# Norm with feed-forward: the step's least value from PSUM, the variance finished on GpSimd, and GpSimd's product first in its step

## The diff under test

The step's lower bound 1e-12 becomes a tile of constants, `least`, in a free part of the PSUM bank pair `spare`, and the step becomes a scalar_tensor_tensor that reads it, for `fq` and `nq` both. VectorE's variance ends with the aggregate; GpSimd's `rsqrt` takes the two small instructions that made `ve` and `away`. In GpSimd's list the product moves ahead of the swish.

```diff
+class QuantLeast(Quant):
     def dve_step(self, dve, t):
         u = t.slot
         dve.wait_ge(self.am, done(t))
+        dve.scalar_tensor_tensor(self.step[:, u], self.amax[:, u], 1 / 6, self.least[:, 0:self.blocks + 1],
+                                 ALU.mult, ALU.max).then_inc(self.st, 1)
+
+class QuantApart(QuantLeast):
+    def dve_step(self, dve, t):
         dve.wait_ge(self.xq, free(t))
-        dve.tensor_scalar(self.step[:, u], self.amax[:, u], 1 / 6, 1e-12, ALU.mult, ALU.max).then_inc(self.st, 1)
+        super().dve_step(dve, t)
...
-        nq = Quant(ph, "nq", U * D, 1.0, work=[ps[:, 7, :]],
+        nq = QuantLeast(ph, "nq", U * D, 1.0, work=[ps[:, 7, :]],
...
+        least = spare[:, at[-1] + 64:at[-1] + 128]
+        fq.least = nq.least = least
...
+            dve.memset(least, 1e-12).then_inc(s_least, 1)
+            dve.wait_ge(s_least, 1)
...
             def variance(p):
                 dve.wait_ge(s_stats, U * p.n + U + LAG)
+                dve.wait_ge(s_shift, free(p))
                 through(dve, s_pass)
                 for k in range(U):
                     ins = dve.bn_aggr(mv[:, p.slot, k], stats[:, p.slot, k])
                 ins.then_inc(s_mv, 1)
-                dve.wait_ge(s_mv, done(p))
-                dve.wait_ge(s_shift, free(p))
-                dve.tensor_scalar(away[:, p.slot], mv[:, p.slot, :, 0], -1.0, None, ALU.mult)
-                dve.tensor_scalar(ve[:, p.slot], mv[:, p.slot, :, 1], EPS_LN, None, ALU.add).then_inc(s_ve, 1)
...
             def rsqrt(p):
+                pool.wait_ge(s_mv, done(p))
+                through(pool, s_pass)
+                pool.tensor_scalar(ve[:, p.slot], mv[:, p.slot, :, 1], EPS_LN, None, ALU.add).then_inc(s_ve, 1)
+                pool.tensor_scalar(away[:, p.slot], mv[:, p.slot, :, 0], -1.0, None, ALU.mult).then_inc(s_away, 1)
                 pool.wait_ge(s_ve, done(p))
                 pool.wait_ge(s_xn, free(p))
                 pool.tensor_tensor(rstd[:, p.slot], ve[:, p.slot], mhalf[:, 0:U], ALU.pow).then_inc(s_rstd, 1)
                 pool.wait_ge(s_rstd, done(p))
+                pool.wait_ge(s_away, done(p))
                 pool.tensor_tensor(shift[:, p.slot], away[:, p.slot], rstd[:, p.slot], ALU.mult).then_inc(s_shift, 1)
...
-            pipeline(pool, TILES, [(K + 1, swish),
+            pipeline(pool, TILES, [(K + 4, lambda t: fq.pool_value(pool, t)),
+                                   (K + 1, swish),
                                    (2, even(rsqrt)),
-                                   (K + 4, lambda t: fq.pool_value(pool, t)),
                                    (5, even(part_lo)),
                                    (8, even(quantised_lo)),
```

More of the change, by code:

```diff
@@ L372, in shaped @@
         return v
-class QuantApart(Quant):
+class QuantLeast(Quant):
     def dve_step(self, dve, t):
@@ L543, in phase_norm_ffn @@
         s_up, s_th, s_h = ([ph.sem(f"{n}{k}") for k in range(2)] for n in ("up", "th", "h"))
-        s_upc, s_down, s_g, s_const, s_whi, s_wlo = ph.sems("upc down g const whi wlo")
+        s_upc, s_down, s_g, s_const, s_whi, s_wlo, s_least, s_away = ph.sems("upc down g const whi wlo least away")
         s_stage = [ph.sem(f"stage{n}") for n in range(len(jobs))]
@@ L668, in _ @@
         def _(dve):
-            prime(dve, s_stats, s_mv, s_ve, s_h[1])
+            prime(dve, s_stats, s_mv, s_h[1])
             fq.prime_dve(dve)
             nq.prime_dve(dve)
+            dve.memset(least, 1e-12).then_inc(s_least, 1)
+            dve.wait_ge(s_least, 1)
             def statistics(t):
@@ L729, in _ @@
         def _(pool):
-            prime(pool, s_rstd, s_shift, s_lo, s_h[0])
+            prime(pool, s_ve, s_away, s_rstd, s_shift, s_lo, s_h[0])
             fq.prime_low(pool)
```

## The computation

```python
def fp4_quant_dequant(x):                      # blocks of 16
    scale = max(max|xb| / 6, 1e-12)
    xn = xb / scale
    idx = searchsorted(_MID, |xn|)
    return _GRID[idx] * sign(xn) * scale

xn = (x - mean) / sqrt(var + 1e-5)
gate = fp4(xn) @ fp4(w_gate).T                 # 256 -> 704
y    = fp4(xn) @ fp4(w_up).T
h    = silu(gate) * y
g    = silu(fp4(h) @ fp4(w_down).T)            # 704 -> 256
```

## Where the time went without the edit

| | |
|---|---|
| median of 3 runs | 1916.29 us (1914.02 to 1916.92) |
| the profiled execution, its own time | 1917.14 us |
| its span in the trace | 1915.3 us |
| VectorE busy over the span | 1473.2 us (77%) |
| TensorE, ScalarE, GpSimd busy | 1390.9, 1199.0, 1205.7 us |
| first and last start of line 389 (one per tile) | 974.2 and 1468.3 us |
| first and last start of line 687 (one per pair) | 938.1 and 1380.6 us |
| line 313 in 1100 to 1300 us (one per pair) | 167 ns |

### Its profile

One profiled execution on the slowest core, in us unless ns is written; L12 is line 12 of the kernel. 1 busy time (PEld: TensorE's weight loads), 2 busy tenths in 40 slices (PEclk: granted clock), 3 DMA queues, 4 the chain that ended last, 5 costly groups with the idle time before them and its releaser, 6 DMA issues. The chain is left out here.

```text
span 1915.3 us, 63179 instructions
## 1 busy us (share of the span) xinstructions
PE 1390.9 (73%) x21895; PEld 953.8 (50%) x21896; DVE 1473.2 (77%) x3767; ACT 1199.0 (63%) x3126; POOL 1205.7 (63%) x1248
## 2 busy tenths in 40 slices
PE   3469999798897355455266777766787689998857
PEld 3435555465564244344134444444455466666646
DVE  7877777665564798888489999999995578888848
ACT  8638888656665687888245454555453467777746
POOL 6658777633333887765246666666675477777747
PEclk9999999999999777777589999999999999999969
DMA  8537767789996576665424444444444112222229
GB/s 260 189 121 194 194 190 195 174 186 201 214 219 184 168 195 181 163 165 154 108 63 95 95 95 93 89 89 94 89 82 92 48 48 52 51 53 49 54 75 291
DMA packets 495361, 256.33 MB, mean 134 GB/s; under 512 B 359358, under 2 KB 484865, under 8 KB 494721
## 3 DMA queue, kind: packets, MB, share of 16 engines
q1 hardware_dynamic: 482658, 219.11, 47.2%
q0 software_dynamic: 12576, 35.67, 6.1%
HBM read 79.52 MB, written 73.44 MB: 80 GB/s over the span
## 5 line engine op out<-in xcount | busy, mean ns | idle before, releaser
L213 PE MATMUL ps<-all_late,l_xq_T 128*128 128x352 f16 x1536 | 256.9, 320 | 121.7 <-DVE ffn_h L697 93.3
L213 PEld LDWEIGHTS ps<-all_late,l_xq_T 128*128 (+1 forms) x1536 | 148.5, 100 | 216.3 <-DVE ffn_h L697 113.8
L213 PE MATMUL ps<-l0moe_W,all_xT_all 128*128 128x16 f16 (+2 forms) x1152 | 190.6, 312 | 38.5 <-ACT all_xT_all L889 22.3
L1421 POOL TENSOR_TENSOR all_late<-experts_se,all_mhalf 128x4 f32<-128x4 f32 (+1 forms) x77 | 76.5, 994 | 160.0 <-DVE experts_se L1530 153.8
L608 PE MATMUL ps<-all_late,ffn_hT 128*128 128x256 f16 x1088 | 132.3, 276 | 58.6 <-ACT l_xq_T L655 57.5
L396 ACT ACTIVATE ffn_fq_big<-ps 128x704 bf16<-128x704 f32 x64 | 48.5, 757 | 191.3 <-DVE ps L389 191.3
L754 POOL TENSOR_TENSOR ffn_h<-ffn_th,ffn_up 128x352 f32<-128x352 f32 x64 | 59.6, 931 | 164.7 <-DVE ps L389 164.7
L2274 POOL TENSOR_TENSOR all_late<-ret_pm,all_late 128x512 f16<-128x512 f32 x128 | 145.7, 1160 | 19.3 <-ACT all_late L2180 19.3
L608 PEld LDWEIGHTS ps<-all_late,ffn_hT 128*128 128x128 f16 x1088 | 102.7, 99 | 92.8 <-ACT l_xq_T L655 61.8
L213 PEld LDWEIGHTS ps<-l0moe_W,all_xT_all 128*128 128x128 f16 x1152 | 84.0, 100 | 120.5 <-ACT all_xT_all L889 26.0
L213 PE MATMUL ps<-moe_E,experts_gT 128*128 x864 | 119.1, 279 | 15.8 <-DMA experts_gT<-slots_dram 11.5
(11 more groups left out here) (296 smaller groups left out, 4689.3 us busy)
## 6 DMA issues: line engine op xcount, KB each, us to landing
rows_dram<-all_late SPq DMA_DIRECT2D x72, 256.0 KB, 2.5
ret_v<-ret_vpad SPq DMA_DIRECT2D x256, 64.0 KB
front_xin<-x SPq DMA_DIRECT2D x16, 512.0 KB, 4.3
x_dram<-front_x SPq DMA_DIRECT2D x16, 512.0 KB, 5.0
all_late<-x_dram SPq DMA_DIRECT2D x64, 128.0 KB
z_dram<-all_late SPq DMA_DIRECT2D x64, 128.0 KB
both_zin<-z_dram SPq DMA_DIRECT2D x16, 512.0 KB, 4.5
both_xin<-x SPq DMA_DIRECT2D x16, 512.0 KB, 4.1
```

The source lines that it names most:

```text
L213: mm = pe.matmul(out, lhs[a], rhs[b], start=first and n == 0, stop=last and n == 2, skip_group_check=True)
L1421: pool.tensor_tensor(rows[:, n % 4, which, :, 0], se[:, u, which], power[:, which], ALU.pow).then_inc(s_time, 1)
```

## On the chip

Change in run time: -3.2%.

The changed kernel takes 1853.74 us (median of 4 runs, 1850.50 to 1856.31) against 1916.06 us: ratio 0.9675, 95% interval 0.9657 to 0.9693, or 62.3 us less. The forecast was 1842 us, 74 us less.

A forecast was written before the change was run, and what follows sets the result against it. VectorE was taken to bound the stage; 3.7 us a pair, 1.85 a tile, of which 1.45 collected over 50 full tiles gives 72 us, plus 2 for head and tail: 74 us less, 1842 us, range 1824 to 1868.

The forecast's parts named there:

- What bounds the stage: Middle of the norm-with-feed-forward stage: VectorE sets the pace, busy 91.78 us in 100 us; a tile takes 8.2 us.
- the main cause: VectorE's step on line 383: most of its 895 ns is hidden wait; the PSUM form saves two times 0.67 us a pair.
- The forecast price of 0.22 us: VectorE's step with PSUM operand: about 0.22 us for 45 values, from the slope of 883 ns for 704 and 696 for 512.
- The wait for GpSimd's product: VectorE idle before line 383: 1.1 us a pair, gone once the product is first in GpSimd's step.
- The variance, 1.26 us a pair: VectorE's lines 686 and 687 move to GpSimd, which takes 1.26 us a pair off VectorE.
- the three pieces: Step, variance and product wait leaving VectorE: together 3.7 us a pair, 1.85 a tile.
- Where it stops: TensorE's loop fills the tile at about 6.6 us; taken as 6.75, a gain of 1.45 us a tile.
- The tail and head: Tail after the last norm pair, already about 6.5 us a tile, gives little; with the head 2 us.
- Slower through GpSimd: GpSimd delivers swish and low parts late; VectorE waits 0.3 us more a tile than saved, about 1931 us; slower 0.03.

## Afterwards

### Why the prediction was right, and where its steps missed

**What bounds the stage, and the main cause: right.** The prediction said that VectorE sets the pace, and that its short step, an instruction on 45 values, spends most of its 895 ns in a hidden wait: a wait while GpSimd works, which the profile counts as busy time. The main cause of the 62.3 us is that this wait is gone. The step fell from 895 to 192 ns, and with the step from PSUM alone the kernel before fell from 1918.4 to 1875.9 us (42.5 us). Before, 47 of 50 steps in the stage (970 to 1380 us) ended within 0.06 us behind GpSimd's running instruction; with the step from PSUM alone, 52 of 55 lay wholly inside a GpSimd instruction and none took over 0.20 us. The forecast price of 0.22 us for such a step held (0.19), although the slope that it was read from gives 0.24. That the PSUM operand does it, and not the other form of instruction, was shown by moving the changed kernel's constants to SBUF and nothing else: the same instruction then took 542 ns in the mean, every long one ended with GpSimd's, and the kernel took 1863.6 us instead of 1853.7. The Trainium skill, "SBUF — State Buffer", section "Who interferes with whom", says that VectorE and GpSimd share one pair of SBUF ports, which tensor_scalar can take in its two-port modes and any VectorE instruction with two SBUF inputs needs against a GpSimd instruction that reads SBUF, and that the later one blocks fully. The ends that fall together within 0.07 us agree with it.

**The wait for GpSimd's product: right in kind.** VectorE's step also waited, visibly, for GpSimd's product of rounded value and step of an earlier tile. This was put at 1.1 us a pair of tiles, and with the product first in GpSimd's list it is gone. The reorder alone takes the kernel before from 1918.4 to 1887.5 us (30.9 us). Step and reorder together, without the moved variance, give 1854.4 us, 63.4 less than the 1917.7 measured beside it: 10 us short of the sum of 42.5 and 30.9. In that kernel the new wait for the load of x (below) stood at 1.0 us a pair; whether it makes up all of the 10 was not measured.

**The variance, 1.26 us a pair: the wrong term of the sum.** Two small VectorE instructions that finish the variance went to GpSimd, and were counted at their duration before, most of which was hidden wait. With the two put back on VectorE in the changed kernel they took 0.17 and 0.16 us, since GpSimd is idle there in the new order, and the time stayed (1854.4 us against 1853.7). A hidden wait belongs to the meeting of two instructions, not to one of them, and the reorder had already ended this meeting (with it alone in the kernel before, the first of the two fell from 1107 to 273 ns). The total of 3.7 us a pair for the three pieces still came out: VectorE's busy time a pair fell from 15.1 to 12.5 us, and the visible wait of 1.1 us went. Which piece brings how much was wrong, not the sum.

**Where it stops: the term that was mis-sized.** Of 1.85 us a tile the prediction collected 1.45 and stopped at 6.75, just above TensorE's loop (its three groups of matmuls and ScalarE's output between them) of 6.6. Measured were 6.99 (16.45 us to 13.98 a pair), 1.2 us a tile. What it missed is the load of x, the norm's input: it has two buffers, is issued when ScalarE's normalising ends and takes 2.9 us. Before, 3.6 us passed until VectorE's statistics of the norm needed it, and no wait showed; with faster steps the statistics wait 1.33 us a pair, and VectorE's half of the swish, which TensorE needs, stands behind them. With the statistics moved behind the swish and the maxima the kernel took 1826.9 us and 6.58 us a tile, and TensorE hardly waited for VectorE any more (apart from its wait for ScalarE's output it was idle 1.5 us in 200): its loop was sized rightly, it was only not what bound the changed kernel. That run moved the statistics' own 0.84 us a pair out of the way too, so the share of the load's wait alone stays open. The middle of the stage gave 58.4 us where 72 were forecast.

**The tail and head: too small.** 2 us were forecast. The head gave nothing and the tail 8.2 us; there the step fell from a mean of 815 to 198 ns, in about 13 tiles, and the wait before it from 6.7 to 1.4 us in all. This miss and that of the middle have opposite signs, so a part of them cancels in the total (62.3 us against 74); that much was luck.

**Slower through GpSimd: did not come.** The feared way was that GpSimd, with more ahead of its half of the swish, would deliver late. It is busy 80% in the middle of the stage, its two new instructions took 0.22 us each, and VectorE shows no wait for it there (1100 to 1300 us).

### What to carry to other kernels

Where a short VectorE instruction is listed with a duration far above its size, compare its end with the end of GpSimd's running instruction; where they fall together it is a wait, and a form of the instruction that reads its second operand from PSUM may take it away, as it did here (895 to 192 ns). When such waits go, look for transfers that landed with little to spare: their slack (here 0.7 us) can be used up, and what stands behind them in the waiting engine's list is then held back too. Price a moved instruction by its length where nothing blocks it, not by the length that includes the wait.

### What the hardware showed unexpectedly

- A scalar_tensor_tensor of 45 values took 192 ns with one input in PSUM and up to 1561 ns with both in SBUF, depending on GpSimd's work beside it.
- The hidden waits changed places when only GpSimd's order changed: on VectorE's first variance instruction the duration fell from 1107 to 273 ns, on the norm's step it rose from 167 to 797 ns. The four short instructions together (the hidden values' step twice a pair, the norm's step and the two of the variance once) stayed near 3.1 to 3.2 us a pair.
